# Attention in a recommender: rows turned in the other PSUM bank, result stores issued behind the read of mixes

**Profile.** The page is one execution under the profiler, slowest core; times in us unless marked ns, Lnnn a source line. Parts: engine busy times, 40 slices in busy tenths (PEclk is TensorE's granted clock), DMA queues, the critical chain, the costliest instruction groups (busy, mean ns, idle before and its releaser), DMA issues. The chain is left out here.

```text
span 4352.5 us, 137841 instructions
## 1 busy us (share of the span) xinstructions
PE 4026.9 (93%) x57871; PEld 3470.3 (80%) x57871; DVE 2442.3 (56%) x3353; ACT 2388.0 (55%) x4087; POOL 2290.3 (53%) x2143
## 2 busy tenths in 40 slices
PE   1999999799999999999999999999999996999998
PEld 1888888687877777777787777877777786989998
DVE  2555545366666666666666666666666663333332
ACT  0333333266666666676666666766666663333332
POOL 6777776066666666666666656666666660000000
PEclk7999999899999999999999999999999998999999
DMA  6222222156676666767667676676766655000000
GB/s 214 51 54 45 58 46 43 42 136 141 158 152 149 154 146 155 151 149 160 146 160 150 150 159 143 157 150 149 161 145 155 146 142 184 24 38 32 23 23 1
DMA packets 928549, 505.05 MB, mean 116 GB/s; under 512 B 703861, under 2 KB 876869, under 8 KB 921461
## 3 DMA queue, kind: packets, MB, share of 16 engines
q1 hardware_dynamic: 910980, 470.13, 45.4%
q0 software_dynamic: 13728, 14.08, 2.3%
q10 hardware_dynamic: 3296, 13.12, 0.8%
HBM read 301.54 MB, written 195.53 MB: 114 GB/s over the span
## 5 line engine op out<-in xcount | busy, mean ns | idle before, releaser
L1022 POOL TENSOR_TENSOR m_diag<-m,minus_diag 117x468 fp32r<-117x468 f32 x1440 | 1484.9, 1040 | 1036.9 <-DVE m L985 1014.1
L926 PE MATMUL psS<-q_heads,q_bd 128*117 128x156 f32 x8640 | 1444.8, 302 | 16.7 <-PEq L91 13.2
L926 PEld LDWEIGHTS psS<-q_heads,q_bd 128*117 128x117 f32 x8640 | 1246.1, 180 | 232.6 <-issue 182.7
L985 DVE TENSOR_REDUCE m<-psS 117x12 f32<-117x468 f32 x1440 | 894.1, 631 | 741.5 <-PE psS L926 726.1
L1041 ACT ACTIVATE e_sb<-psS 117x468 f32<-117x468 f32 x1438 | 778.8, 565 | 248.2 <-PE psS L934 232.0
L934 PE MATMUL psS<-m_diag,ones_block 117*117 117x468 f32 x1438 | 691.6, 481 | 65.8 <-POOL m_diag L1022 58.4
L723 ACT ACTIVATE v_sb<-psP,is_sample 117x512 f32<-117x512 f32 x810 | 497.7, 685 | 156.4 <-PE psP L704 153.7
L378 PE MATMUL dnn_ps<-dnn_xT,dnn_w_part 128*128 128x256 f32 (+1 forms) x3840 | 501.4, 292 | 52.9 <-PEq L91 52.9
L954 PEld LDWEIGHTS psO<-e_sb,v_sb 117*32 117x32 f32 x34432 | 406.3, 110 | 178.9 <-issue 174.6
L378 PEld LDWEIGHTS dnn_ps<-dnn_xT,dnn_w_part 128*128 128x128 f32 (+1 forms) x3840 | 484.0, 198 | 69.7 <-issue 53.7
L225 POOL DMA_INDIRECT dnn_x<-in_table,dnn_rows_now x325 | 451.5, 1389 | 153.8 <-issue 96.6
(11 more groups left out here) (68 smaller groups left out, 3236.3 us busy)
## 6 DMA issues: line engine op xcount, KB each, us to landing
q_heads<-q_rows SPq DMA_DIRECT2D x1080, 78.0 KB
o_rows<-o_back SPq DMA_DIRECT2D x267, 312.0 KB, 2.7
q_rows<-qr SPq DMA_DIRECT2D x540, 117.0 KB, 2.6
q_bd<-q_rows SPq DMA_DIRECT2D x810, 78.0 KB
o_dense<-o_rows SPq DMA_DIRECT2D x534, 117.0 KB
xt<-x_rows SPq DMA_DIRECT2D x180, 117.0 KB
att_rows<-x_out SPq DMA_DIRECT2D x174, 117.0 KB
x_rows<-dnn_x SPq DMA_DIRECT2D x16, 1248.0 KB, 4.6
```

The costliest lines, as they stand in the source:

```text
L926: last = nc.tensor.matmul(psS[0:T, b % RING, j * HC:(j + 1) * HC], q_bd[u % Q_RING][:, hf, g].rearrange("p s f -> p (s f)"), q_heads[u % Q ...
L985: nc.vector.tensor_reduce(m[:, b % RING, :], psS[0:T, b % RING, 0:HALF * HC].rearrange("p (h f) -> p h f", h=HEADS), AX_X, ALU.max).then_i ...
L1022: nc.gpsimd.tensor_tensor(m_diag[:, b % RING], m[:, b % RING, :].unsqueeze(2).to_broadcast([T, HEADS, F]), minus_diag[0:T, :].unsqueeze(1) ...
```

**Starting point.**

- time, median of 3 runs: 4347.51 us (4347.05 to 4350.4)
- profiled execution: time, span: 4354.3 us, 4352.5 us
- mean granted clock of TensorE: 0.976 of full speed
- busy: TensorE, weight loads: 4026.9 us (93%), 3470.3 us (80%)
- busy: VectorE, ScalarE, GpSimd: 2442.3, 2388.0, 2290.3 us
- 880 to 3500 us: TensorE busy, granted clock: 2521.42 of 2620.00 us, 1.00
- from issue to landing, o_rows<-o_back (median): 2.7 us
- stores att_rows<-x_out: 174 transfers of 117 KB

**Task.**

```python
def _interact(x, wq, wv, wr):
    b, f, e = x.shape
    d = e // H
    q = jnp.einsum('bfe,oe->bfo', x, wq).reshape(b, f, H, d)
    v = jnp.einsum('bfe,oe->bfo', x, wv).reshape(b, f, H, d)
    scores = jnp.einsum('bihd,bjhd->bhij', q, q) / d ** 0.5
    attn = jax.nn.softmax(scores, axis=-1)
    out = jnp.einsum('bhij,bjhd->bihd', attn, v).reshape(b, f, e)
    return jax.nn.relu(out + jnp.einsum('bfe,oe->bfo', x, wr))

for i in range(ATT_LAYERS):
    att = _interact(att, att_wq[i], att_wv[i], att_wr[i])
```

**Change tried.** New rows are turned into psP's second bank, B, and ScalarE takes them from there; the values stay in bank A, and TensorE's wait for the take ahead of them is gone. In SP's loop the store of a result is issued behind the read of the mixes and no longer ahead of it.

```diff
--- before.py
+++ after.py
@@ -686,7 +686,7 @@
         def pe_turn(pe, s):
 
             for g in range(G4):
-                last = nc.tensor.transpose(psP[:, A, g * T:(g + 1) * T], xt[s][:, g, :, :].rearrange("p b e -> p (b e)"),
+                last = nc.tensor.transpose(psP[:, B, g * T:(g + 1) * T], xt[s][:, g, :, :].rearrange("p b e -> p (b e)"),
                                            ident[0:T, 0:T])
             last.then_inc(x_turned, 1)
 
@@ -707,7 +707,7 @@
 
         def act_take(act, ring):
 
-            nc.scalar.activation(x[ring][:].rearrange("p g s f -> p (g s f)"), psP[:, A, 0:XN], ACT.Copy) \
+            nc.scalar.activation(x[ring][:].rearrange("p g s f -> p (g s f)"), psP[:, B, 0:XN], ACT.Copy) \
               .then_inc(x_ready, 1)
 
         def act_copy_qr(act, s):
@@ -895,14 +895,14 @@
                     if k >= 3 and first(k) and step(k) + 1 < STEPS:
                         sp.wait_ge(x_turned, turned(k))
                         load_xt(sp, stream(k), (step(k) + 1) * STEP + stream(k) * CHUNK)
-                    if u >= LAG and is_out(u - LAG):
-                        sp.wait_ge(out_ready, outs(u - LAG))
-                        store_out(sp, step(u - LAG) * STEP + stream(u - LAG) * CHUNK + BEHIND, outs(u - LAG - 1) % 2)
                     if 0 <= u - 2 < added:
                         if u > 2:
                             sp.wait_ge(res_added, u - 2)
                         sp.wait_ge(o_out, O_OUT * (u - 1))
                         read_o(sp, u % 2)
+                    if u >= LAG and is_out(u - LAG):
+                        sp.wait_ge(out_ready, outs(u - LAG))
+                        store_out(sp, step(u - LAG) * STEP + stream(u - LAG) * CHUNK + BEHIND, outs(u - LAG - 1) % 2)
                     if u + 2 < units:
                         sp.wait_ge(q_out, Q_OUT * (u + 1))
                         read_q(sp, (u + 2) % Q_RING, u % 2)
@@ -972,8 +972,6 @@
                     if u is not None and u + 1 < units:
                         if u + 2 < units:
                             pe.wait_ge(qr_copied, 2 * (u + 1))
-                        if u + 3 < units and first(u + 3):
-                            pe.wait_ge(x_ready, u + 1)
                         pe_values(pe, (u + 1) % X_RING, layer(u + 1))
 
             @block.vector
```

**After the run.** Change in run time: +1.2%.

The changed kernel takes 4399.65 us (median, 4396.6 to 4404.35) where the kernel before, run beside it, takes 4348.57 us: the ratio is 1.0118, 95% interval 1.0101 to 1.0136. It is 51 us slower, and 37 us of faster time had been forecast.

A forecast was written before the change was run, and what follows sets the result against it. TensorE was taken as the limit in the attention stage, about 900 to 3640 us. The terms summed as 4347.5 - 32 - 8 + 3 = 4310.5, so about 4311 us, range 4292 to 4337 us.

The forecast's parts named there:

- The turn in bank B: Attention, units where turn and values share a slot: TensorE's values need no wait for ScalarE's take; -32 us.
- The read of the mixes: SP, 87 units with a store: mixes read up to 1.4 us earlier, so TensorE waits less for m_diag; -8 us.
- The later read of q: SP, units with a store: the store delays q's read by up to 1.3 us, TensorE hardly waits for q_heads; +3 us.
- The way to the slower side: q late by 1.33 us in all 87 store units: +84 us, 4431 us; with half a microsecond, 4359 us; slower 0.05.

**Why the prediction was wrong.**

The main cause: on SP the store of a result, 1536 packets of 156 bytes in two transfers, was moved behind the read of the mixes and so came to stand ahead of the read of the next queries, q, for which TensorE then waited. With that move alone the kernel took 4405.98 us beside 4342.73, 63.3 us slower, and TensorE's matmuls waited 65.2 us for q_heads, their operand from q, in place of 3.2. With the changed kernel's store sent as 128 packets of 1872 bytes at the same place, the wait was 9.8 us in place of 83.3, and the kernel took 4292.33 us and not 4399.65 (the kernel before: 4349.44).

**The turn in bank B, which spares TensorE the wait for ScalarE's take out of bank A, forecast at -32 us: right in direction, about a third of the size.** With it alone the kernel took 4331.06 us beside 4342.73, -11.7 us. The wait it removes was really 34.4 us. What failed in it was "I count nearly all of it", after a look at m_diag only. The next thing TensorE needs is q as well, SP sets when that comes, and it didn't come earlier: the waits for q_heads rose by 15.3 us and those for m_diag by 4.7. That the matmuls hardly waited for q (3.2 us) was read as room; it was a stream that arrived just in time.

**The read of the mixes, forecast up to 1.4 us earlier and worth -8 us: the reason was wrong, the size about right.** The read starts 3.84 us after the write in place of 3.89, because it waits until the write has landed, and the store had been issued inside that wait. The mixes do come sooner, as the store's packets are no longer ahead of them: by the updates of their semaphore they landed 3.0 us after the read was issued, and 5.7 us before. So VectorE's wait for them fell from 144.1 to 37.4 us, and TensorE's for m_diag from 58.4 to 47.2 us, 11 us.

**The later read of q, with the store now ahead of it on SP, forecast at +3 us: this is the step that failed.** It was argued that the store loses SP nothing where SP had waited for the relu, and that 5.6 us of waits for q_heads meant slack. SP's time was taken as the whole price. But SP had waited for the relu in only 28 cases, for 26.7 us. Most of the store's issue had lain in another wait, that for the landing of the mixes; this one grew from 122.9 to 284.9 us, and in the rounds with a store the read of q now starts 0.95 us later and q has landed 1.3 us later. Nor was there slack: in 54 of 85 such rounds of the kernel before SP had less than 0.1 us left. Of the two prices, SP's time and packets, it is nearly all the packets. With long packets SP's issue took 596 ns in place of 654 at the median and SP had only 0.10 us free in a round, yet the 63 us that the new order costs fell to about 11, and q landed 2.3 us earlier. With the store behind the read of q, SP's issues were the same and the kernel took 4495.6 us beside 4342.73: the write of the mixes then went right behind the store and was readable after 5.16 us in place of 3.84. With the stores issued by ScalarE the read of q began no sooner (6.56 us), though that run's 4413.12 us also hold a delay of ScalarE's exps.

**Left out: the clock.** The forecast had no term for it. Behind waits for q TensorE's granted clock was 1.2 and not 2.4 GHz in eight stretches, 37.5 us together (13.7 us before), and the same matmuls were busy 12 us longer; with long packets no stretch was left between 900 and 3500 us.

The way to the slower side that was named, q late in every unit with a store, is what happened, with the store's new place alone at 63 / 87 = 0.73 us a unit, between the 0.5 and the 1.33 us that were priced. It got a chance of 0.05.

The two parts are additive: 63.3 - 11.7 = 51.6 us, measured 51.1.

The page "DMA: Bandwidth & Descriptors" of the Trainium skill says in its section "Issuing engines are not separate DMA queues" that transfers started by different engines run on the same 16 DMA engines and interleave, so that a second issuer only saves its sequencer's time. The run with ScalarE's stores agrees: SP's time was saved, its read of q began no sooner, and the kernel took 4413.12 us in place of 4399.65.

The same page's section "Specifications" asks for at least 512 bytes a transfer piece for full rate, and says that below it the engine reads, modifies and writes. The runs agree with the direction: the same bytes in pieces of 1872 and not 156 are worth 108 us in the changed order. No run here shows the mechanism.

What stays open is the size of that effect. By the durations in the trace a packet of 156 bytes takes 17 ns and one of 1872 bytes 120 ns, so an estimate of the store's hold on each of 16 engines is 1536 x 17 / 16 = 1.63 us or 128 x 120 / 16 = 0.96 us. The 0.67 us between them times 87 stores is 58 us, about half of the 108 us won. 28 us of the 108 are TensorE's own shorter busy time at the full clock, in which the two profiled executions differ. Whether the rest is the landing of the writes, or lateness handed from round to round, wasn't tried. The 156-byte packets are those of all transfers of that size together, and longer packets are both fewer and longer pieces in memory; the runs don't part the two.

**What to carry to other kernels.**

Before a transfer is moved in a shared queue, ask what will be issued right behind it and how soon that is needed: by the three places tried here, a transfer of many short packets does least harm behind the urgent writes and inside a wait for a landing, and most ahead of something that is waited for. Better still, make its packets long. A wait of nearly nothing for a stream is no proof of slack; see how much free time its issuer has in each round, not in the mean, and where the round's waits lie. And a gain of tens of microseconds from a removed wait is to be counted only up to the next supplier, whose times don't move with it.

**What the runs showed of the hardware.**

The time SP needed to issue a transfer hardly followed its number of packets: 654 ns at the median for 768 packets of 156 bytes, 596 ns for 64 of 1872 bytes, the bytes being the same. What changed with the packets is when the transfers behind them landed. With the store ahead of the read of q, q landed 3.05 us after its last issue with short packets, 1.78 us with long ones; the mixes, written a whole read of q later, were readable after 3.84 and 3.02 us. With the store ahead of the read of the mixes the short packets cost as well: with the rows turned in bank B the kernel took 4331.06 us with short ones (the kernel before: 4342.73) and 4279.23 us with long ones (4344.50), 1.2% of the whole time for 174 transfers of 117 KB.

Waits of 2 us came with a lower clock. In the changed kernel all eight stretches at 1.2 GHz in the attention began within 1 us of the end of a wait of TensorE for q of 1.8 to 2.9 us; with the turn's bank changed alone, with long packets and with no store there was none between 900 and 3500 us. A wait of 3.25 us without a lower clock behind it shows that the length of one wait doesn't settle it.
